# First-stage convolution from four shifted copies of the projected rows

## The diff under test

Before the loop nothing is folded any more. In each slot TensorE makes the projected rows themselves: `in_product` gives the 256 channels of h (six split matmuls, like the gate), and ScalarE writes them, halved, into one of two buffers `p_of`. Four DMA transfers within SBUF lay the rows, shifted by 0 to 3 tokens, on four blocks of 32 partitions of `taps_of`, so that the 32 channels of a group and the four taps stand together on 128 partitions. The convolution of a group is then one fp32 matmul with 32 output rows, eight in all. The two buffers of `taps_of` lie in `w2`, whose upper half is therefore loaded last; the other expert loads are issued one a slot. The high part of the normalized rows is now written by ScalarE from PSUM. The pipeline is deeper (it begins at slot -6), PSUM banks and the orders of all engines are new, and the queries for the second attention are made at other places.

```diff
-        FIRST, LAST = -3, NS + 1
+        FIRST, LAST = -6, NS + 1
...
+        taps_of = [w2[:, 8 + 4 * i:12 + 4 * i, :, :].rearrange("p e k d -> p (e k d)")
+                   .rearrange("p (r c t) -> p r c t", r=P // CG, c=IC) for i in range(2)]
...
+        p_of = [sb(f"p_{i}", IC, K - 1 + T) for i in range(2)]
...
+            def load_experts(i):
+
+                e, (dst, src) = slice(4 * (i // 3), 4 * (i // 3) + 4), ((w1, e_w1), (wg, e_wg), (w2, e_w2))[i % 3]
+                sp.dma_start(dst[:, e], src[:, e]).then_inc(expert_in, 16)
+
+            def spread_taps(b):
+
+                wait(sp, ev["p_ok"], b + 1)
+                wait(sp, ev["conv_mm"], b - 1)
+                for k in range(K):
+                    sp.dma_start(taps_of[b % 2][CG * k:CG * k + CG, :, :, :], p_of[b % 2][:, :, k:k + T]
+                                 ).then_inc(taps_in[b % 2], 16)
...
+            for b in range(NS):
+                spread_taps(b)
+                if b == 0:
+                    load_x(3)
+                if b == 1:
+                    load_xres(1)
+                    sp.dma_start(lw[:, :], late_w).then_inc(late_in, 16)
+                if 2 <= b < 12:
+                    load_experts((0, 1, 2, 3, 4, 5, 6, 7, 9, 10)[b - 2])
...
+            for i in range(2):
+                sp.wait_ge(ev["conv_mm"], NS - 1 + i)
+                load_experts(3 * (2 + i) + 2)
...
+                    modulated(hn_p[0][:, :], hn_ps, 1, 0, t + 3).then_inc(ev["high_ok"], 1)
...
+                    nc.scalar.mul(p_of[(t + 3) % 2][:, :, K - 1:K - 1 + T], p_ps, 0.5).then_inc(ev["p_ok"], 1)
...
-            for c in range(IC):
-                mm(ps[:, 1 + c, :], w_h[:, c, :], conv_bd[:, c, :, :]).then_inc(conv_m_mm, 1)
...
+            def split_product(dst, chunks):
+                for i, c in enumerate(chunks):
+                    for n, (wp, xp) in enumerate(PARTS):
+                        ins = mm(dst[:, i, :], w_in_p[wp][:, c, :], hn_p[xp][:, :], n == 0, n == len(PARTS) - 1)
+                return ins
+
+            def in_product(b):
+                if first(b):
+                    pe.wait_ge(w_low_ok, 1)
+                wait(pe, ev["low_ok"], b + 1)
+                wait(pe, ev["pT_ok"], b - 4)
+                wait(pe, ev["p_ok"], b)
+                split_product(p_ps, range(IC)).then_inc(ev["p_mm"], 1)
...
-            def conv(b, c):
-                wait(pe, ev["h_ok"], b)
-                for k in range(K):
-                    for n, (wp, xp) in enumerate(PARTS):
-                        ins = mm(conv_ps[c], conv_m[wp][:, c, k, :], hn_p[xp][:, k:k + T], k == 0 and n == 0,
-                                 k == K - 1 and n == len(PARTS) - 1)
-                ins.then_inc(ev["conv_mm"] if c == IC - 1 else ev["conv0_mm"], 1)
+            def conv(b):
+                wait(pe, ev["ys_ok"], b)
+                pe.wait_ge(taps_in[b % 2], K * 16 * (b // 2 + 1))
+                for c in range(IC):
+                    for r in range(P // CG):
+                        ins = mm(conv_ps[CG * r:CG * r + CG, c, :], conv_w[:, c * (P // CG) + r, :],
+                                 taps_of[b % 2][:, r, c, :])
+                ins.then_inc(ev["conv_mm"], 1)
...
-                    v.tensor_copy(hn_p[0][:, K - 1:K - 1 + T], hn_t[:, :]).then_inc(ev["hnhigh_ok"], 1)
```

More of the change, by code:

```diff
@@ L235, in bank @@
             return v
-        gate_ps = bank(0, IC, T)
-        conv_ps = (bank(1, T), bank(5, T))
+        hn_ps = bank(0, T)
+        av_ps = bank(0, HPC, S)
+        s_ps = bank(1, HC, T)
         hT_ps = bank(2, TT, I)
[L240 to L246, removed]
+        out_ps = bank(2, T)
+        conv_ps = bank(3, IC, T)
+        y_ps = bank(3, TT, D)
+        p_ps = bank(4, IC, T)
+        pT_ps = bank(4, TT, HS)
+        yT_ps = bank(4, T)
+        gate_ps = bank(5, IC, T)
         x1_ps = bank(6, TT, D)
@@ L255, in adaln_block_kernel @@
         s2_ps_of = [bank(0, TT, HS), bank(6, TT, HS)]
[L256 removed]
+        q_ps_of = [bank(5, T), bank(3, T)]
         setup_in = [sem(f"setup_in{i}") for i in range(3)]
         x_in_sem = [sem(f"x_in{i}") for i in range(4)]
[L261 removed]
+        xres_in = [sem(f"xres_in{i}") for i in range(2)]
+        taps_in = [sem(f"taps_in{i}") for i in range(2)]
         late_in = sem("late_in")
         expert_in = sem("expert_in")
[L265 removed]
         means_ok = sem("means_ok")
[L267 to L268 removed]
         mod_ok = sem("mod_ok")
[L270 removed]
+        w_high_ok, w_low_ok = sem("w_high_ok"), sem("w_low_ok")
         fc_c_ok = sem("fc_c_ok")
[L272 removed]
+        (c_tanh_ok, c_ready, slot_q_mm, mod_mm, fc_g_ok, fc_mean_mm, slot_bd_ok, key_q_mm, out_m_mm,
          bias_mm, dve_chain) = (sem(n) for n in [
[L274 removed]
+             "c_tanh_ok", "c_ready", "slot_q_mm", "mod_mm", "fc_g_ok", "fc_mean_mm", "slot_bd_ok",
              "key_q_mm", "out_m_mm", "bias_mm", "dve_chain"])
@@ L314, in load_x, with load_xres @@
                 sp.dma_start(x_in[:, b, :, :], x_tok[:, b, :, :]).then_inc(x_in_sem[i], 16)
+            def load_xres(i):
+                b = slice(XRES_LOADS[i], XRES_LOADS[i + 1])
+                sp.dma_start(xres[:, b, :], x_feat[:, b, :]).then_inc(xres_in[i], 16)
+            def load_experts(i):
[7 more added lines that the diff above has]
+                                 ).then_inc(taps_in[b % 2], 16)
+            load_x(0)
             load_setup(0)
-            load_x(0)
             load_setup(1)
+            load_x(1)
             load_setup(2)
[L320 to L327, removed]
+            load_x(2)
+            load_xres(0)
+            for b in range(NS):
[7 more added lines that the diff above has]
+                    load_experts((0, 1, 2, 3, 4, 5, 6, 7, 9, 10)[b - 2])
             sp.wait_ge(ev["n1_ok"], NS)
@@ L342, in _ @@
             nc.gpsimd.memset(means[:, :], 1.0 / I).then_inc(means_ok, 1)
-            nc.gpsimd.memset(conv_bd[:, :, :, :], 0.0).then_inc(zeroed, 1)
             nc.gpsimd.memset(eps[:, :], EPS)
             nc.gpsimd.memset(half_neg[:, :], -0.5)
-            for x in hn_p:
-                nc.gpsimd.memset(x[:, 0:K - 1].bitcast(F32), 0.0)
+            for x in p_of:
+                nc.gpsimd.memset(x[:, :, 0:K - 1], 0.0)
             nc.gpsimd.memset(he_t[:, :, :], 0.0).then_inc(pool_ready, 1)
@@ L429, in _ @@
             nc.scalar.activation(c_tanh[:, :], part("c_t"), ACT.Tanh, scale=0.5).then_inc(c_tanh_ok, 1)
-            for c in range(IC):
-                act.wait_ge(conv_m_mm, 1 + c)
-                nc.scalar.mul(conv_m[0][:, c, :, :], bank(1 + c, K, P), 0.5).then_inc(conv_m_ok, 1)
+            act.wait_ge(setup_in[1], 16)
+            for c in range(0, 2 * IC, IC):
+                nc.scalar.copy(w_in_p[0][:, c:c + IC, :], w_in[:, c:c + IC, :]).then_inc(w_high_ok, 1)
             def modulated(dst, src, scale_at, shift_at, b):
@@ L450, in slot @@
             def slot(t):
-                if t == NS:
-                    queries(5)
+                if exists(t + 3):
+                    wait(act, ev["hn_mm"], t + 4)
+                    modulated(hn_t[:, :], hn_ps, 1, 0, t + 3)
+                    wait(act, ev["gate_mm"], t + 3)
+                    modulated(hn_p[0][:, :], hn_ps, 1, 0, t + 3).then_inc(ev["high_ok"], 1)
+                if exists(t - 2):
+                    wait(act, ev["pT_mm"], t - 1)
+                    nc.scalar.copy(prob_t[:, :, :], pT_ps).then_inc(ev["pT_ok"], 1)
+                if exists(t + 2):
+                    wait(act, ev["gate_mm"], t + 3)
+                    nc.scalar.activation(g_tanh[:, :, :], gate_ps, ACT.Tanh, scale=0.5).then_inc(ev["gtanh_ok"], 1)
+                if t == NS - 1:
+                    queries(0, 1)
                 if exists(t - 1):
@@ L459, in slot @@
                     ins.then_inc(ev["exp_ok"], 1)
[L460 to L464, removed]
-                if t == NS:
[L466 to L471, removed]
-                    setup_copies()
[L473 to L480, removed]
+                if t == NS:
+                    nc.scalar.activation(table_load[:, :], eps[:, 0:1], ACT.Silu)
+                if exists(t + 3):
+                    wait(act, ev["p_mm"], t + 4)
+                    if t + 3 >= 2:
+                        act.wait_ge(taps_in[(t + 3) % 2], K * 16 * ((t + 3) // 2))
+                    nc.scalar.mul(p_of[(t + 3) % 2][:, :, K - 1:K - 1 + T], p_ps, 0.5).then_inc(ev["p_ok"], 1)
+                if t == -2:
+                    setup_copies()
                 if exists(t + 1):
@@ L487, in slot @@
                     ins.then_inc(ev["ys_ok"], 1)
+                if t == NS - 1:
+                    queries(2)
                 if exists(t):
@@ L491, in slot @@
                     modulated(h2_all[:, t, :], n2_ps, 4, 3, t).then_inc(ev["h2_ok"], 1)
+                if exists(t - 1):
+                    wait(act, ev["v_mm"], t)
+                    wait(act, ev["av_mm"], t - 1)
```

(182 more changed lines are left out.)

167 lines of the change are left out of this document (60 added, 107 removed).

## What the kernel has to compute

```python
p = h @ in_proj_w.T                      # 256 tokens x 512
h, gate = p[..., :256], silu(p[..., 256:])
conv = conv1d(h, conv_w, padding=(3, 0), groups=8) + conv_b   # 4 taps, groups of 32 channels
h = conv * gate
m = silu(layernorm(h) @ fc_w.T + fc_b) @ cproj_w.T + cproj_b
out = (m + h) @ out_w.T                  # x1 = x + ga * out
```

## Baseline

| what | value |
|---|---|
| time, median of 3 runs | 266.58 us (266.03 to 271.84) |
| profiled execution: its time, its span | 266.13 us, 264.3 us |
| busy TensorE, VectorE, ScalarE, GpSimd | 247.0, 201.4, 134.6, 104.1 us |
| chain that ended last | TensorE 81%, VectorE 8%, ScalarE 5% |
| DMA in the loading slices | 417 to 425 GB/s |
| landing of a 768 KB token load, a 1 MB expert load | 10.4 us, 26.8 or 25.9 us |
| landing of a 128 KB store | 1.7 us |

### One profiled run, no edit

The page is one execution under the profiler, slowest core; times in us unless marked ns, Lnnn a source line. Parts: engine busy times, 40 slices in busy tenths (PEclk is TensorE's granted clock), DMA queues, the critical chain, the costliest instruction groups (busy, mean ns, idle before and its releaser), DMA issues.

```text
span 264.3 us, 5397 instructions
## 1 busy us (share of the span) xinstructions
PE 247.0 (93%) x1870; PEld 215.7 (82%) x1870; DVE 201.4 (76%) x676; ACT 134.6 (51%) x330; POOL 104.1 (39%) x205
## 2 busy tenths in 40 slices
PE   6879899999999999999999999897999989999983
PEld 5669789999999999999999998664745778888872
DVE  3756688888988988988988896644455279999990
ACT  2211254455455554554545545375545427777772
POOL 2201344234324424514523522310100048999983
PEclk9899999999999999999999999999999999999999
DMA  6999999300000000000000095000000000111111
GB/s 217 373 425 419 421 420 421 125 6 0 2 0 2 0 1 2 0 2 0 4 0 0 4 211 108 2 0 0 2 0 2 2 0 20 49 56 41 60 42 60
DMA packets 6506, 23.14 MB, mean 88 GB/s; under 512 B 720, under 2 KB 2896, under 8 KB 4816
## 3 DMA queue, kind: packets, MB, share of 16 engines
q1 hardware_dynamic: 6480, 22.81, 23.4%
HBM read 20.71 MB, written 2.10 MB: 86 GB/s over the span
## 4 chain that ended last, share of the span: by engine, by line
PE 81%; DVE 8%; ACT 5%; issue 2%; POOL 1%; DMA 1%; POOLq 0%; DVEq 0%; ACTq 0%
PE ps L577 66%; PE ps L580 15%; DMA sw<-setup_w 1%; ACT prob L457 1%; DVE conv_bd L918 1%; DVE sth L980 1%; POOL rs L355 1%; DVE work L1077 1%; DVE conv_bd L1125 1%; ACT h_all L447 1%; DVE mx L1022 0%; DVE work L1157 0%; ACT L506 0%; DVE prob L1050 0%; DVE conv_m_low L933 0%
## 5 line engine op out<-in xcount | busy, mean ns | idle before, releaser
L580 PE MATMUL ps<-sw,work 128*128 128x128 f32 x258 | 43.0, 278 | 3.5 <-DVE work L1077 0.9
L580 PEld LDWEIGHTS ps<-sw,work 128*128 128x128 f32 x258 | 30.0, 141 | 9.3 <-issue 2.2
L577 PE MATMUL ps<-hn_p_high,conv_m_high 128*128 128x256 f32 x128 | 37.5, 293 | 0.0
L577 PE MATMUL ps<-hn_p_low,conv_m_high 128*128 128x256 f32 x128 | 36.1, 282 | 0.0
L577 PE MATMUL ps<-hn_p_high,conv_m_low 128*128 128x256 f32 x128 | 36.0, 282 | 0.0
L361 POOL COPY xres<-work 128x256 f32<-128x256 f32 x16 | 6.3, 396 | 59.5 <-DVE work L1042 59.5
L457 ACT ACTIVATE prob<-ps,ebias 128x256 f32<-128x256 f32 x32 | 14.9, 470 | 23.9 <-DVE ebias L1026 23.9
L577 PEld LDWEIGHTS ps<-hn_p_high,conv_m_high 128*128 128x128 f32 x128 | 24.3, 190 | 0.0
L577 PEld LDWEIGHTS ps<-hn_p_high,conv_m_low 128*128 128x128 f32 x128 | 24.2, 189 | 0.0
L577 PEld LDWEIGHTS ps<-hn_p_low,conv_m_high 128*128 128x128 f32 x128 | 24.1, 188 | 0.0
L355 POOL TENSOR_TENSOR rs<-ve,half_neg 128x2 f32<-128x2 f32 x32 | 22.4, 701 | 2.5
(11 more groups left out here) (160 smaller groups left out, 663.4 us busy)
## 6 DMA issues: line engine op xcount, KB each, us to landing
w<-e_w SPq DMA_DIRECT2D x8, 1024.0 KB, 26.8
wg<-e_wg SPq DMA_DIRECT2D x4, 1024.0 KB, 25.9
xres<-x_feat SPq DMA_DIRECT2D x1, 2048.0 KB, 15.5
out<-xres SPq DMA_DIRECT2D x16, 128.0 KB, 1.7
x_in<-x_tok SPq DMA_DIRECT2D x2, 768.0 KB, 10.4
x_in<-e_b SPq DMA_DIRECT2D x4, 256.0 KB, 4.7
x_in<-e_bg SPq DMA_DIRECT2D x4, 256.0 KB, 7.5
sw<-setup_w SPq DMA_DIRECT2D x1, 704.0 KB, 7.8
```

The costliest lines, as they stand in the source:

```text
L577: return nc.tensor.matmul(dst, lhs, rhs, start=first, stop=last)
L580: return nc.tensor.transpose(dst, src, ident)
```

## Timing with the edit

Slower: a run takes 6.4% more time than it did.

| | before | after |
|---|---|---|
| median (lowest to highest) | 266.93 us (266.03 to 271.84) | 286.28 us (282.83 to 290.24) |
| ratio after / before, 95% interval | | 1.064 (1.054 to 1.074) |
| profiled execution: its time, its span | 266.13, 264.3 us | 290.24, 288.3 us |

The kernel became slower by 6%. The profile after is that of the longest of the four runs, a disturbed one that the ratio leaves out, so it is read for what ends the waits and not for the last microsecond.

The account below looks back on a forecast made before the run. TensorE was taken to bound the first stage: its slot falls from 9.57 to 8.7 us, 0.87 x 16 = 14 us, and head and tail give 2 us less, so 250 us, range 243 to 261.

Parts of the forecast that it names:

- the price of the copies: First stage, transfer queue: the copies move 1 MB a sample, 2.5 us at the 420 GB/s of the loading slices.
- over a slot to land: First stage: the copies of a sample have more than one slot to land.
- The way to slower that the prediction named: Copies queue behind 1 MB of experts; a set taking 10.5 us sets the slot, 282 us; chance of slower 0.08.
- eight matmuls of 32 output rows: Convolution of a sample on TensorE: eight fp32 matmuls of 256 columns cost about 0.88 us, running on four column groups.
- VectorE did not come to bind: First stage: VectorE loses a cast of 0.27 us and falls from 8.49 to 8.2 us a slot, close to TensorE.
- The slot was forecast at 8.7 us: First stage: TensorE at 8.3 us a slot plus some waits gives 8.7 us, against 9.57 us before.
- 14 us forecast: First stage: 0.87 us less a slot, times 16, is 14 us.
- not 1.27: TensorE per slot: 2.86 us dropped, 0.71 and 0.88 us added, so 1.27 us less.
- the six new products: TensorE per slot: six products for the projected rows, of the same kind as the dropped 24, add 0.71 us.
- the head and the tail of the stage: Head loses folding but gains three slots of filling; tail has queries moved into idle time: together 2 us less.

## Afterwards

### Why the prediction was wrong

**Main cause.** The kernel became slower because each of the four copies writes its 256 KB into only 32 partitions. The transfer engines then need 9.0 us for a sample's 1 MB (the copies' share of the queue, with what the loads lose beside them), and with the paced expert loads on the same queue they are full through most of the first stage, so that TensorE waits for the copies: in 60 to 130 us it idles 12.7 of 70 us, and a slot is 10.8 us where it was 9.57, with 1.8 to 2.0 us of idle ahead of the convolution. With the same bytes in the same rows, but each copy spread over all 128 partitions, the engines needed 3.5 us a sample and the kernel took 259.0 us, against 286.3 us for the change; the kernel before took 266.4 us beside it. What the expert loads in the queue add was read from the trace and not tried alone: between 160 and 170 us, with only copies in the queue, TensorE of the changed kernel is never idle. Why 32 partitions are dear stays open: each then also gets eight rows of a copy and not two, from four source partitions and not one, and no run tried these apart.

**The step that failed** was the price of the copies. The prediction gave a sample's 1 MB "2.5 us at the 420 GB/s of the loading slices" and more than a slot to land. That rate belongs to loads from memory that write all 128 partitions in long rows. The copies ran at 116 GB/s. The sum of one slot should have been 9.0 us of copies and 2.8 us of experts against TensorE's own work; "over a slot to land" was no reserve, since what was short was throughput, and a later landing only delays the next issue. The way to slower that the prediction named came out: it put a set of copies at 10.5 us in the queue, the slot at that length and the kernel at 282 us. Measured were a median landing of 9.1 us for one copy (13.6 us for one that TensorE waited for), slots of 10.8 us and 286 us. The chance given to it, 0.08, was too low.

The Trainium skill has a page with this trap, "SBUF — State Buffer", section "Door 1: The DMA port swizzle (why `[64,N]` ≈ `[32,N]`)": a transfer that touches only partitions 0 to 31 reaches 8 of the 16 ports and is given there as 189 GB/s at 1 MiB, against 328 over all partitions. The runs agree in direction and are steeper: 116 GB/s to 32 partitions, 300 to 128, for transfers within SBUF. The page also says that 64 partitions are hardly faster than 32; here, with copies cut in two halves of 64, it was 214 GB/s, nearly twice the rate to 32. In that run the two halves stood in the queue together, and which ports a packet used is not in any trace, so the ports as such are not shown.

**What was right, and what was luck.** The convolution takes 1.00 us where 0.88 was forecast for its eight matmuls of 32 output rows. VectorE did not come to bind. The slot was forecast at 8.7 us, 8.3 of TensorE's work and 0.4 of waits, and with copies over all 128 partitions the 14 slots after the first are 8.68 us on average. From sample 0 to sample 15 that kernel gains 14.25 us (143.12 before, 128.87 then), against 14 us forecast. But this agreement is in part luck. TensorE is never idle there between 60 and 130 us, and a slot in the middle of the stage is 8.88 us, the distance of these two fc_c products:

```profile
87.34 1.06 PE L608 MATMUL ps<-fc_c,work 128*128 128x128 f32 x8
...
92.80 0.47 PE L608 MATMUL ps<-hn_p_high,w_in_p_high 128*128 128x256 f32 x1
...
93.84 0.44 PE L611 MATMUL ps<-sw,work 128*128 128x128 f32 x2
...
96.22 1.06 PE L608 MATMUL ps<-fc_c,work 128*128 128x128 f32 x8
```

So no wait shows (one that ends while a product is still in the pipeline would not), and from start to start TensorE's products take 0.7 us a slot less and not 1.27. The average is 8.68 us because the first two and the last two slots are shorter, 7.88 to 8.49 us. From the start of the gate's six products to the start of the next one it is 1.04 us (92.80 to 93.84), where in the kernel before it was 0.78 us:

```profile
80.75 0.37 PE L577 MATMUL ps<-hn_p_high,w_gate_p_high 128*128 128x256 f32 x1
...
81.53 0.28 PE L577 MATMUL ps<-hn_p_high,conv_m_high 128*128 128x256 f32 x1
```

By the same distances the fc_c product takes 0.98 us and not 0.82, the convolution 0.12 more than forecast, and the six new products 0.08 more. The prediction took old work to cost the same at a new place in the order; why it does not was not tried.

**What was wrong besides.** The prediction gave the head and the tail of the stage together 2 us less, and had the sign wrong. Even with copies over 128 partitions (called wide from here on) the first fc_c product comes at 27.68 us and not at 23.11, 4.6 us later, for the convolution of the first sample starts at 23.77 us, behind the setup products, with TensorE at a granted clock of 0.67 in 10 to 20 us, where it was 0.83 before. From the last fc_c product to the first expert product it takes 27.84 us and not 25.23, 2.6 us more. So 14.25 less 4.6 and 2.6 leaves the 7.0 us by which the profiled span of that kernel is below the one before, and even with cheap copies the kernel took 259 us and not 250. What in the new orders costs the head and the tail was read from the traces and not tried.

**Where the loss sits.** Between the profiled runs with narrow copies (to 32 partitions, the change as it is) and with wide ones lie 31.0 us, where the medians are 27.3 us apart: 8.6 ahead of the second sample's fc_c product (43.69 against 35.06), 22.4 in the 14 slots that follow (143.87 against 121.49), none behind them. In the head the slow copies share the queue with inputs of 1.25 and 1.5 MB that are issued between them; that these make it dear is read from the order of the issues and not tried. Waiting also went with a lower clock there: in 30 to 40 us TensorE is busy 6.23 of 10 us and granted 0.80 on average, between its levels of 1.2 and 2.4 GHz, and 9.27 us and 1.00 with wide copies. Later it kept the full clock at 7.76 busy of 10 us (100 to 110 us).

**Smaller parts of the price.** Rows that begin on multiples of 256 bytes, at both ends, brought the 9.0 us to 7.4 and the kernel to 273.2 us; rows of 2 KB in place of 1 KB brought 8.0 us and 283.8 us, of which part can be that fewer rows begin off such a multiple. Neither alone makes the change a gain. By the Trainium skill, "DMA: Bandwidth & Descriptors", section "How a descriptor splits into AXI transactions", a piece that begins off such a boundary is read from the boundary below it, in accesses of at most 256 bytes. A row of 1 KB then takes five accesses and not four: an estimate of a fifth less when aligned, if time goes with their number. Measured was 17% less, which agrees with it; that the accesses are the cause is not shown.

### What to carry to other kernels

Price a transfer within SBUF by the partitions that it writes, not by the rate of the kernel's loads: here 1 MB cost 9.0 us of engine time to 32 partitions at a time, 4.9 to 64 and 3.5 to 128. Do not take old work to cost the same at a new place in an engine's order: six unchanged products went from 0.78 to 1.04 us, start to start. When work moves from an engine to the transfer queue, add up the queue's time per slot with everything else on it, the paced loads too, and compare that with the engine's new slot; a transfer with a slot of slack still binds if the queue is full. Look in the chain of waits for whether a late transfer delays the issue of the next.

### What the runs showed of the hardware that was not expected

- Four copies in a row to 32 partitions each, all 128 together, do not make up for one another: 116 GB/s, though the queue held several of them at a time. A packet of 1 KB took 117 ns, 49 ns in copies to 128 partitions; with one copy a sample to 32 partitions in place of four it took 83 ns, so that part of the price comes with the four together.
- Slow copies also slow what shares the queue with them: packets of 8 KB took 510 ns on average over the kernel with copies to 32 partitions, 358 ns over that with copies to 128, and 315 ns in the kernel before, which has no copies.
- Whether a row of 1 KB goes to its own partition or to the other half of SBUF makes no difference: 4.9 against 5.0 us a sample, 263.4 against 263.7 us with two transfers of 64 partitions for each copy.
- Alignment to 256 bytes at both ends is worth 17% of the engine time at rows of 1 KB (7.4 against 9.0 us), more than doubling the length of the rows (8.0 us).
